# Two streams woven from a one-sequence program, piece by piece

### Which function is being tuned?

```python
x = ln(x + L0_attn(x))   # linear attention, elu + 1
x = ln(x + L0_ffn(x))    # 8 experts, top 1
x = ln(x + L1_attn(x))   # latent q, k, v with rope, 16 heads, softmax
x = ln(x + L1_ffn(x))    # 2 layers: local attention in windows of 64 (l2-normed, rotary), gelu FFN
x = ln(x + L2_attn(x))   # Taylor attention, 8 heads
x = ln(x + L2_ffn(x))    # silu gate, two 512 x 512 gelu layers
x = ln(x + L3_attn(x))   # cos/sin attention, cumulative sums, 16 heads
x = ln(x + L3_ffn(x))    # shared expert + top 2 of 8 experts
```

### Which lines change?

On four engines the body of a turn becomes a generator `sequence(c, s)` for one stream. It is cut into pieces by `yield` with a nominal time, and `woven` merges the two streams' pieces by that time at build time; nothing is timed on the chip. `SKEW` is 0, so that both streams have the same nominal times, and stream 0 goes first where they are equal. `COURSE` is longer than all nominal times of a turn, so that turns don't overlap. Within a piece, one stream's operations follow each other. The excerpt shows the pieces whose order differs from before most, and the weaver; the many other stages are rewritten in the same way.

```diff
+COURSE, SKEW = 438, 0
+        def lane(sequence, s):
+            for c in range(TURNS):
+                for at in sequence(c, s):
+                    yield COURSE * c + SKEW * s + at
+        def woven(sequence):
+            lanes = [lane(sequence, s) for s in S2]
+            due = {s: next(lanes[s]) for s in S2}
+            while due:
+                s = min(due, key=due.get)
+                due[s] = next(lanes[s], None)
+                if due[s] is None:
+                    del due[s]
...
 # VectorE
-                for s in S2:
-                    l2_kq(s)
-                    l2_vals(s)
+                yield 9
+                l2_kq(s)
+                yield 15
+                l2_vals(s)
...
 # TensorE
                 for i in range(4):
                     for j in range(4):
-                        for s in S2:
-                            l2_shifted(s, i, j)
+                        yield 34.5 + 10 * i + 1.7 * j
+                        l2_shifted(s, i, j)
                         if i < 3:
-                            for s in S2:
-                                l2_scores(s, i + 1, j)
+                            l2_scores(s, i + 1, j)
                     if i < 3:
-                        for s in S2:
-                            l2_max(s, i + 1)
+                        yield 42 + 10 * i
+                        l2_max(s, i + 1)
...
+                    yield at + 90
+                    transposed(s, 1 + 2 * L)
                     for n in range(4):
-                        for s in S2:
-                            l3_project(s, L, n)
+                        l3_project(s, L, n)
...
 # ScalarE
-                for s in S2:
-                    keep_stacks(s)
-                    masked(s, 0, "mask2", st_in, l2_qm)
+                yield 17
+                keep_stacks(s)
+                yield 22
+                masked(s, 0, "mask2", st_in, l2_qm)
...
-                    for t in range(2):
-                        for s in S2:
-                            if t == 0:
-                                l3_square(s, L, 0)
-                        for s in S2:
-                            l3_keep_q(s, L, t)
-                        for s in S2:
-                            if t == 0:
-                                l3_square(s, L, 1)
-                        for s in S2:
-                            l3_square_q(s, L, t)
+                    yield at + 91
+                    l3_square(s, L, 0)
+                    l3_keep_q(s, L, 0)
+                    yield at + 94
+                    l3_square(s, L, 1)
+                    yield at + 97
+                    l3_square_q(s, L, 0)
+                    yield at + 101.5
+                    l3_keep_q(s, L, 1)
+                    l3_square_q(s, L, 1)
...
-                for s in S2:
-                    keep_xT(s, 7)
-                    l6_angles(s, 0)
-                for s in S2:
-                    l6_angles(s, 1)
+                yield 345.5
+                keep_xT(s, 7)
+                yield 350
+                l6_angles(s, 0)
+                l6_angles(s, 1)
...
-                for s in S2:
-                    keep_xT(s, 8)
-                    l7_silu(s)
+                yield 416.5
+                keep_xT(s, 8)
+                yield 419
+                l7_silu(s)
```

More of the change, by code:

```diff
@@ L684, in _, with sequence @@
             pe.wait_ge(s_constr, 1)
-            for c in range(TURNS):
+            def sequence(c, s):
                 def transpose_x(s, k, ready=None):
@@ L1041, in l7_shared_down @@
                     ins.then_inc(l7_y[s], 1)
-                for s in S2:
-                    transpose_x(s, 0)
-                for s in S2:
-                    transposed(s, 0)
-                    l2_down(s)
-                for s in S2:
-                    l2_up(s)
-                for s in S2:
-                    pe.wait_ge(l2_split[s], l2_split.at(c))
-                    pe.wait_ge(l2_vs[s], l2_vs.at(c))
-                    stack(s, st_full)
-                for s in S2:
-                    pe.wait_ge(st_in[s], st_in.at(c, 3))
+                yield 2
@@ L1056, in _ @@
+                transpose_x(s, 0)
+                yield 7
+                transposed(s, 0)
+                l2_down(s)
+                yield 9.5
+                l2_up(s)
+                yield 16
+                pe.wait_ge(l2_split[s], l2_split.at(c))
+                pe.wait_ge(l2_vs[s], l2_vs.at(c))
+                stack(s, st_full)
+                yield 25
+                pe.wait_ge(st_in[s], st_in.at(c, 3))
                 for j in range(4):
-                    for s in S2:
-                        l2_scores(s, 0, j)
@@ new lines, in sequence @@
+                        l2_max(s, i + 1)
+                    yield 43 + 10 * i
+                    l2_values(s, i)
+                yield 75
+                sums(s, 4, "rows8", l2_ob, l2_dn)
+                yield 77.5
+                spread(s, 4, l2_rb, l2_bc)
+                yield 82
+                l2_out(s)
+                for L in range(2):
+                    at = 86 * L
+                    yield at + 88
+                    transpose_x(s, 1 + 2 * L)
+                    yield at + 90
+                    transposed(s, 1 + 2 * L)
+                    for n in range(4):
+                        l3_project(s, L, n)
+                    yield at + 107
+                    l3_project_v(s, L)
+                    yield at + 117
+                    l3_pair(s, L, 0)
@@ L1107, in _ @@
[L1107 to L1133, removed]
+                            yield at + 149
@@ new lines, in sequence @@
+                            l3_o_turn(s, L, 0)
+                    yield at + 155
+                    l3_o_turn(s, L, 1)
+                    yield at + 156.5
+                    l3_out(s, L)
+                    yield at + 158.5
+                    transpose_x(s, 2 + 2 * L)
+                    yield at + 160
+                    transposed(s, 2 + 2 * L)
+                    l3_back(s, L)
+                    yield at + 164
+                    l3_normed(s, L)
+                    yield at + 165.5
@@ new lines, in sequence @@
+                    l3_ffn(s, L)
+                    yield at + 171.5
+                    l3_ffn_out(s, L)
+                yield 266
+                transpose_x(s, 5, l4_xnd)
+                yield 268.5
+                transposed(s, 5)
+                l4_project(s)
+                yield 273
+                pe.wait_ge(l4_split[s], l4_split.at(c))
+                pe.wait_ge(l4_vd[s], l4_vd.at(c))
+                stack(s, l4_stf)
+                yield 280
+                pe.wait_ge(l4_stin[s], l4_stin.at(c, 3))
@@ L1134, in _ @@
+                l4_halves(s)
                 for i in range(2):
                     for j in range(4):
[L1136 to L1163, removed]
@@ L1178, in _ @@
[L1178 to L1186, removed]
+                        yield 282 + 6.8 * i + 1.7 * j
+                        l4_scores(s, i, j)
+                    yield 290.3 + 6.8 * i
+                    l4_values(s, i)
@@ new lines, in sequence @@
+                yield 298.5
+                sums(s, 2, "rows16", l4_oin, l4_dn)
+                yield 300
+                spread(s, 2, l4_rb, l4_bc)
+                yield 302
+                l4_out(s)
+                yield 306.5
+                transpose_x(s, 6)
+                yield 308
+                transposed(s, 6)
+                l5_gates(s)
+                yield 316
+                l5_hidden(s, "h1", l5_hA, 4, l5_h0, None, (0,))
+                yield 319.5
+                l5_hidden(s, "h1", l5_hA, 4, l5_h0, None, (1,))
@@ new lines, in sequence @@
+                yield 327
+                l5_hidden(s, "h2", l5_hB, 6, l5_h1, l5_h1, (0,))
+                yield 330.5
+                l5_hidden(s, "h2", l5_hB, 6, l5_h1, l5_h1, (1,))
+                yield 338
+                l5_out(s)
+                yield 345
+                transpose_x(s, 7)
+                yield 347
+                transposed(s, 7)
+                l6_project(s)
+                l6_project_v(s, range(3))
+                yield 356
+                l6_project_v(s, (3,))
@@ new lines, in sequence @@
+                yield 359
+                l6_denominator(s)
+                for h in range(H3 + 2):
+                    yield 367 + 2.2 * h
+                    if h > 1:
+                        l6_values(s, h - 2)
+                    if h < H3:
+                        l6_scores(s, h)
+                yield 408
+                l6_out(s)
+                yield 416
+                transpose_x(s, 8)
+                yield 418
+                transposed(s, 8)
+                l7_logits(s)
@@ L1188, in _ @@
+                l7_shared_up(s)
+                yield 425
+                l7_shared_down(s)
+                yield 433
+                pe.wait_ge(l7_routed[s], l7_routed.at(c))
+                place(STREAMS * c + s, 1, P[s][0])
```

(249 more changed lines are left out.)

225 lines of the change are left out of this document (35 added, 190 removed).

### What did one profiled run look like?

How to read it: one execution, slowest core, us unless ns; L and a number is a source line. 1 busy time by engine, 2 the same in 40 slices (tenths; PEclk the granted TensorE clock), 3 DMA queues, 4 the chain that set the end, 5 groups by cost and what they waited for, 6 DMA issues and landing times.

```text
span 2074.0 us, 28162 instructions
## 1 busy us (share of the span) xinstructions
PE 1528.6 (74%) x9958; PEld 1219.1 (59%) x9958; DVE 1008.5 (49%) x3000; ACT 844.3 (41%) x2458; POOL 398.3 (19%) x388
## 2 busy tenths in 40 slices
PE   5493968779778686787968667788686877877650
PEld 5383746657566474666656547575574756755650
DVE  4534565732546556523364766225556574144224
ACT  1032455643415356353334645424254564341220
POOL 2303051310011414100020432000205041001006
PEclk8696889879988888889979888799798988989895
DMA  8363000000000000000000000000000000000661
GB/s 345 127 221 139 1 1 1 1 1 1 0 3 8 1 1 1 1 1 0 1 11 1 1 1 1 1 1 1 11 1 1 1 1 1 1 1 18 216 179 56
DMA packets 36075, 70.48 MB, mean 34 GB/s; under 512 B 4960, under 2 KB 25056, under 8 KB 34912
## 3 DMA queue, kind: packets, MB, share of 16 engines
q1 hardware_dynamic: 32864, 62.39, 8.8%
q0 software_dynamic: 3072, 6.30, 0.9%
HBM read 49.40 MB, written 19.27 MB: 33 GB/s over the span
## 4 chain that ended last, share of the span: by engine, by line
PE 54%; DVE 20%; ACT 9%; POOL 6%; issue 6%; SPq 3%; DMA 3%; DVEq 0%; POOLq 0%; ACTq 0%
PE P L587 49%; DVE scr L488 2%; PE P L839 2%; DVE scr L1828 2%; POOL scr L2202 1%; ACT scr L1371 1%; DMA scr<-rows 1%; ACT scr L1333 1%; DVE scr L1821 1%; POOL rstd L2211 1%; DVE tiny L1756 1%; PE P L821 1%; ACT opr L1270 1%; DVE scr L1806 1%; POOL tiny L2225 1%
## 5 line engine op out<-in xcount | busy, mean ns | idle before, releaser
L587 PE MATMUL P<-scr 128*128 128x64 f32 (+4 forms) x2112 | 267.3, 351 | 11.8 <-ACT scr L1371 8.2
L587 PE MATMUL P<-opr 128*128 128x256 f32 (+1 forms) x896 | 211.9, 335 | 46.4 <-ACT opr L1277 34.0
L587 PE MATMUL P<-scr,resident 128*128 128x256 f32 (+2 forms) x1200 | 238.8, 355 | 0.3
L2211 POOL TENSOR_TENSOR rstd<-ve,const 128x2 f32<-128x2 f32 x64 | 45.7, 714 | 992.6 <-DVE ve L1693 970.1
L587 PEld LDWEIGHTS P<-scr 128*128 128x128 f32 (+2 forms) x2112 | 183.9, 154 | 65.1 <-issue 16.2
L587 PEld LDWEIGHTS P<-scr,resident 128*128 128x128 f32 (+1 forms) x1200 | 204.2, 201 | 25.8 <-issue 2.1
L587 PEld LDWEIGHTS P<-opr 128*128 128x128 f32 x896 | 161.3, 221 | 93.0 <-issue 71.3
L1838 DVE CUSTOM_DVE_ANT_0 scr<-P,const,tiny 128x128 f32<-128x128 f32 (+1 forms) x256 | 92.2, 413 | 98.0 <-PE P L587 97.9
L1333 ACT ACTIVATE scr<-scr,tiny 128x128 f32<-128x128 f32 (+1 forms) x256 | 113.4, 444 | 58.2 <-DVE tiny L1838 57.8
L2225 POOL TENSOR_TENSOR tiny<-tiny,const 128x8 f32<-128x8 f32 (+1 forms) x48 | 106.4, 2232 | 94.1 <-DVE tiny L1793 94.1
L587 PE MATMUL P<-opr,constr 128*128 128x256 f32 x512 | 107.7, 308 | 20.1 <-DVE scr L1747 18.9
(11 more groups left out here) (232 smaller groups left out, 2804.0 us busy)
## 6 DMA issues: line engine op xcount, KB each, us to landing
resident<-in_l SPq DMA_DIRECT2D x39, 384.0 KB, 3.0
resident<-in_l SPq DMA_DIRECT2D x23, 578.0 KB, 3.7
rows<-resident SPq DMA_DIRECT2D x4, 2688.0 KB, 29.7
scr<-rows SPq DMA_DIRECT2D x62, 64.0 KB, 3.8
rows<-scr SPq DMA_DIRECT2D x62, 64.0 KB, 3.4
resident<-in_l SPq DMA_DIRECT2D x1, 3114.0 KB, 11.3
resident<-in_l SPq DMA_DIRECT2D x1, 2816.0 KB, 18.5
small<-in_small SPq DMA_DIRECT2D x1, 2588.0 KB, 15.1
```

Of the source, the lines that this page charges most:

```text
L587: return pe.matmul(out_, lhsT, rhs, start=start, stop=stop)
L2211: g.tensor_tensor(rstd[s][:, :], ve[s][:, :], C("mhalf", 0, 2), ALU.pow).then_inc(rstd_ready[s], 1)
```

### How long did it take before?

| what | value |
|---|---|
| time, median of 3 runs | 2075.69 us (2075.37 to 2078.01) |
| time of the profiled execution | 2075.79 us |
| its span | 2074.0 us |
| TensorE matmul (PE) busy | 1528.6 us, 74% |
| TensorE weight load (PEld) busy | 1219.1 us, 59% |
| VectorE (DVE) busy | 1008.5 us, 49% |
| ScalarE (ACT) busy | 844.3 us, 41% |
| GpSimd (POOL) busy | 398.3 us, 19% |
| chain that ended last | PE 54%, DVE 20%, ACT 9%, POOL 6%, issue 6% |

### Faster or slower?

The kernel now needs 1.1% less time.

The changed kernel takes 2055.8 us (median of 4 runs, 2049.83 to 2059.59) against 2076.85 us before (median of 4): 21 us less, ratio 0.9894, 95% interval 0.9863 to 0.9924. The profiled execution took 2059.59 us, its span is 2057.6 us.

The account below looks back on a forecast made before the run. No engine is full; chains of hand-overs between streams bound each stage. Per turn 4.3 + 2.4 + 0.5 - 1.2 - 0.7 = 5.3 us, over four turns 21 us slower: 2097 us, between 2080 and 2114.

Parts of the forecast that it names:

- The late stack: Ahead of the stack matmuls: stream 0's stack waits for stream 1's split, ending stage about 4.3 us later each turn.
- The projections: QKV projections: stream 1's first square comes later, chain over GpSimd loses about 1.2 us, twice a turn.
- Tanh and sine: Alternating tanh and sine adds two table loads of 1.28 us, counted as 0.5 us lost a turn.
- Row maxima and l7: TensorE's 0.54 us wait for row maxima shrinks about 0.4 us three times a turn; last gating stage saves about 0.7 us.
- The length of a turn: The body was taken as four turns of about 380 us each.
- The other side: Stack's lag absorbed by ScalarE's copies, rotary and feed-forward chains some 2 us shorter each: near 2066 us; faster, chance 0.11.

### Why was the prediction wrong?

It forecast 2097 us, 21 us slower; measured were 2055.8 us, 21 us faster. Outright: the costs that were forecast are real and are in the measured time, but gains that the sum left out outweigh them. In the two traces the stretches that grew add up to 23.1 us and those that shrank to 41.0 us, where the prediction had counted 7.6 us of gains. The largest is the feed-forward part (FFN) of l3, through GpSimd's new order: that one order alone, given to the kernel before, took 10.0 us off (2079.01 to 2069.04). With several later orders put back together, l5's among them, the changed kernel took 6.8 us more, about 3 us of it in l6's heads, which were left as changed and ran at a lower clock.

Much of what was gained is TensorE's clock, which fell less. In l2's tail (row sums, their spread and the output, 189 matmuls) and at l4's squares it is 14 us between the two traces, and for these the cause is only partly known; in the FFN it is about 6 of 10 us, and at l5's gates 2.8 us were lost to it. As an estimate from these stretches, clock makes about 17 us (6.6 + 7.4 + 6 - 2.8) of the 17.8 us by which the body became shorter, and the reorderings' own gains and costs about cancel. The clock moves with the order, though: GpSimd's order alone brought it from one fast FFN stretch in eight to four.

- **The late stack.** Forecast: the matmuls that stack stream 0's split keys and queries wait for stream 1's split, 4.3 us a turn, 17 us in all. Right in mechanism, too dear by 4 us: 13.3 us between the traces; alone in the kernel before it cost 13.9 us, and with it put back in the changed kernel 8.3 us were gained. The 4.3 us is near what comes out (4.1 us) with the longer of the two measured stacks, 3.60 us, taken for both; with 2.69 and 3.60 us the same working gives 3.2 us a turn, and 3.3 us were measured.
- **The projections.** Forecast: 1.2 us for each layer, 9.6 us in all, since stream 1's first square comes later. The square does come later (6.3 against 3.8 us after the first matmul), but the stretches lost 4.2 us. That stream 0 finishes early and the other engines work on it in the gap would explain it; no run put this order back alone, so that is not shown.
- **Tanh and sine.** Forecast: 0.5 us a turn for two more table loads of 1.28 us. Measured: 0.7 us a turn (77.9 to 80.7 us over four); with tanh and sine (and the orders around them) put back the stretch was 77.9 us again.
- **Row maxima and l7.** Forecast: 1.2 us a turn gained at the waits for the row maxima and 0.7 us at l7's gates. The l2 loop, which holds those waits, gained 0.4 us a turn as a whole, l7 1.2 us.
- **The step that failed: the list of changed orders.** The sum had terms for reordered work on VectorE, TensorE and ScalarE and none for GpSimd's own order, which the excerpt of the change leaves out too; so it put the FFN at nothing. On GpSimd the change moved stream 1's bias additions from between the two streams' inverse square roots to ahead of both. In one of the FFN's second layers the chain of waits of the kernel before passes through root, bias and root, 2.16 us from root to root; after the change it is 0.99 us. The FFN fell from 114.2 to 104.2 us; with this order put back alone it was 113.7 us. Part of this is the order, 0.4 us at the same granted clock in a first layer and 0.8 us in a second, and the larger part is that TensorE then kept a higher clock in the stretch, 0.87 against 0.75 to 0.78 in seven of eight stretches. The order is not all that sets that clock: with it put back in the changed kernel, five of the eight stretches stayed at 0.87 or 0.88.
- **l5 had no term.** Letting both streams' halves of the hidden layer alternate takes a wait of 0.93 us ahead of stream 1's output away; the stretch falls by about 1.07 us in every turn at full clock, 4.3 us in all. With the later orders put back, among them l5's, the stretch was 129.15 us again, as before, and the kernel took 2062.63 us.
- **No term for the granted clock.** l2's tail and l4's squares gained 14 us (6.6 and 7.4) with the same matmuls. In the tail the granted clock was 1.00 in three turns, before in one; at 1.00 it takes 11.09 us, at 0.76 14.34 us.
- **The length of a turn.** The prediction put it at about 380 us; it is 434 us (1737.9 us over four turns). No term of its sum hangs on that.

The other side that was named, 2066 us, counted on a lag absorbed by ScalarE's copies and on chains shortened because one stream finishes early. The lag was not absorbed, and the FFN's chain became shorter through GpSimd's order, not through an early stream. That its 2066 us lies nearer to the measured time is luck.

**What stays open.** Why the clock holds in the tail of l2. Neither the late stack nor the l2 loop by pieces is enough: with the late stack alone in the kernel before no turn reached 1.00, and with the early stack in the changed kernel one did; in the four profiles that have both, 15 of 16 did. Neither is needed either: with GpSimd's order alone in the kernel before, two of four did. For l4's squares neither ScalarE's order there nor VectorE's order of norms and sums ahead of them, each put back, brought the low clock of 0.61 or 0.71 back; what does was not tried. The four executions of the changed kernel differ by 9.8 us, with mean granted clocks of 0.854 (2059.59 us) to 0.859 (2049.83 us). The gains of the l2 loop, of l7 and of the heads were not tested alone.

### What carries over to other kernels?

List the new order on every in-order engine before summing, the least busy one too: GpSimd was 19% busy here, and its small inverse square root stood on the chain behind an addition that nothing waited for yet. Put work that is ready early and wanted late ahead of the link of a chain, not between two of them. A change of order is judged by stretch and granted clock as well as by total time, because a few us won in one stretch can come back elsewhere as clock: of 14 us won by putting the early stack back, 8 us were lost again in the tails behind it.

### What was not expected of the hardware?

A short VectorE instruction grew while GpSimd added: the 128x2 addition that feeds stream 1's inverse square root took 0.68 or 0.69 us in all eight FFN stretches before, when it ran beside a bias addition, and 0.17 us in all eight after. The timeline rows, before and then changed:

```profile
857.13 0.69 DVE L1876 TENSOR_SCALAR ve<-mv 128x2 f32<-128x2 f32 x1
```

```profile
852.19 0.17 DVE L1895 TENSOR_SCALAR ve<-mv 128x2 f32<-128x2 f32 x1
```

In the row of before it ended 0.03 us after GpSimd's addition (857.07 + 0.72 us). So the bias could hold the root up in two ways, by its own place in the queue and by delaying the root's input, but the two do not add up. In this second layer the input stood ready at 857.82, and the queue held the root until 858.55. In a first layer, with one addition, the chain of waits runs through the slowed VectorE addition (1640.27, 0.69 us) to the root at 1641.03. The slowed addition explains why VectorE is busy for 6.5 us in an FFN stretch of before and for 6.0 us after, with the same work. In the rows at tanh and sine, a switch cost the 1.28 us of its table load and hardly more: a tanh ended at 954.21, the load started at 954.22, and the sine at 955.52.

The Trainium skill, "ScalarE: Activation LUTs", section "What ACT_TABLE_LOAD costs", puts a switch at 1283 ns for the load and some 1380 ns for a drain; the load agrees, the drain is not seen here.
